# Moving second-attention mixes beside scores in TensorE's order

## The diff under test

A function goes over TensorE's finished list. For each second-attention score it looks at the places 1 behind, 1 ahead, 2 behind, 2 ahead and so on up to 4. At the first of them that holds a second-attention mix it stops: the mix is taken out and put directly behind or ahead of the score (on the side where it was), unless nothing stands between or a mix, a score, `proj` or `out` does. Only this list changes; the lists of the other engines, and the order in which the fills take their banks, are as before.

```diff
-PE_ORDER = in_order(FILLS_AT, FILLS_AT_OF, HEADS_ON_PE, HEADS_ON_PE_OF, PE_ONCE)
+def tiled_together(order, reach):
+
+    out = list(order)
+    is_f = lambda item, what: item[0] == what and not HEADS[item[1]].att
+    for score in [item for item in order if is_f(item, "score")]:
+        at = out.index(score)
+        for step in [d for n in range(1, reach + 1) for d in (n, -n)]:
+            to = at + step
+            if not 0 <= to < len(out) or not is_f(out[to], "mix"):
+                continue
+            between = out[min(at, to) + 1:max(at, to)]
+            if not between or any(item[0] in ("mix", "score", "proj", "out") for item in between):
+                break
+            item = out.pop(to)
+            out.insert(out.index(score) + (1 if step > 0 else 0), item)
+            break
+    return out
+
+
+PE_ORDER = tiled_together(in_order(FILLS_AT, FILLS_AT_OF, HEADS_ON_PE, HEADS_ON_PE_OF, PE_ONCE), 4)
```

## What the kernel has to compute

```python
h = tokens(x)                                   # 16x16 patches @ W + b, class token, positions: (64, 197, 192)
# first attention: 8 heads of 96
q, k, v = LN(h) @ w_q, LN(h) @ w_k, LN(h) @ w_v
h = h + softmax(q @ k.T / sqrt(96) + pos_bias) @ v @ w_o
# second attention: 12 heads of 64, query and key normalised per head
q, k, v = LN(h) @ qkv_w + qkv_b
o = softmax(LN64(q) / 8 @ LN64(k).T) @ v        # per head
h = h + (gates(h) * o) @ proj_w + proj_b        # 2 shared gates, top 2 of 10 routed gates
```

## The kernel as it stood

| | us |
|---|---|
| median of the timed runs | 596.5 (596.46 to 596.53) |
| the profiled execution: time / span | 596.14 / 594.3 |
| busy: TensorE matmul | 556.4 (94%) |
| busy: TensorE weight load | 479.6 (81%) |
| busy: ScalarE | 414.5 (70%) |
| busy: VectorE | 379.7 (64%) |
| busy: GpSimd | 261.2 (44%) |
| idle of TensorE ahead of L1516 (second-attention scores) | 4.9 |
| idle of TensorE ahead of L1553 (second-attention mixes) | 1.3 |

### Its profile

The page is one execution under the profiler, slowest core; times in us unless marked ns, Lnnn a source line. Parts: engine busy times, 40 slices in busy tenths (PEclk is TensorE's granted clock), DMA queues, the critical chain, the costliest instruction groups (busy, mean ns, idle before and its releaser), DMA issues.

```text
span 594.3 us, 12277 instructions; the slowest of 8 cores (590.0 to 594.3 us)
## 1 busy us (share of the span) xinstructions
PE 556.4 (94%) x3894; PEld 479.6 (81%) x3894; DVE 379.7 (64%) x1289; ACT 414.5 (70%) x1248; POOL 261.2 (44%) x240
## 2 busy tenths in 40 slices
PE   5866889999999999999999999999999999999687
PEld 4855878888898877987898778988898888977556
DVE  1734667876686557755785557676676668658651
ACT  3336836888678667788759767788768778885382
POOL 3006534743383337432563236333472348436341
PEclk8895999999999999999999899999999999999696
DMA  8699520030004000040004000030000000000000
GB/s 170 131 125 187 137 65 2 2 80 3 0 12 81 2 1 2 2 91 1 1 12 81 2 2 1 11 81 2 2 2 12 2 1 1 11 2 2 10 2 11
DMA packets 26721, 19.95 MB, mean 34 GB/s; under 512 B 10694, under 2 KB 26075, under 8 KB 26465
## 3 DMA queue, kind: packets, MB, share of 16 engines
q1 hardware_dynamic: 26657, 19.17, 16.1%
HBM read 17.75 MB, written 1.41 MB: 32 GB/s over the span
## 4 chain that ended last, share of the span: by engine, by line
PE 79%; ACT 6%; SPq 5%; DVE 4%; issue 3%; POOL 3%; DMA 1%; ACTq 0%; DVEq 0%
PE bank_q L1388 18%; PE bank_t L1527 9%; PE bank_q L1459 7%; PE bank_c L1542 7%; PE bank_s L1516 7%; PE bank_s L1505 6%; PE bank_c L1553 6%; PE bank_q L1366 5%; PE bank_q L1477 5%; PE bank_q L1395 5%; PE bank_q L1468 3%; ACT prob L1655 2%; ACT ximg L1692 1%; DMA late<-in_L_ffn_wg_w 1%; SPq L1244 1%
## 5 line engine op out<-in xcount | busy, mean ns | idle before, releaser
L2108 POOL TENSOR_TENSOR prob<-prob,rec 99x394 f32<-99x394 f32 x160 | 146.7, 922 | 215.0 <-DVE rec L2003 136.0
L1664 ACT ACTIVATE probt<-bank_t 99x396 f32<-99x396 f32 x160 | 77.4, 499 | 30.4 <-PE bank_t L1527 25.7
L2102 POOL TENSOR_TENSOR ss<-ss,eps_pow 99x12 f32<-99x12 f32 x32 | 73.8, 2313 | 43.2 <-DVE ss L1900 43.0
L1655 ACT ACTIVATE prob<-bank_s,negmax 99x197 f32<-99x197 f32 x192 | 79.3, 426 | 19.3 <-DVE negmax L1989 16.9
L1527 PEld LDWEIGHTS bank_t<-ident,prob 99*99 99x99 f32 x640 | 74.2, 171 | 14.0 <-issue 7.4
L1527 PE MATMUL bank_t<-ident,prob 99*99 99x99 f32 x640 | 82.9, 260 | 2.3 <-POOL prob L2108 2.2
L1989 DVE TENSOR_REDUCE negmax<-bank_s 99x2 f32<-99x394 f32 x96 | 51.7, 564 | 31.3 <-PE bank_s L1516 28.5
L1655 ACT ACTIVATE prob<-prob,negmax 99x197 f32<-99x197 f32 x128 | 57.4, 452 | 10.7 <-DVE negmax L1985 9.2
L1979 DVE CUSTOM_DVE_ANT_0 prob<-bank_s,dist 99x197 f32<-99x197 f32 x128 | 41.4, 361 | 23.3 <-PE bank_s L1505 11.5
L1642 ACT ACTIVATE late<-bank_q,aff 128x198 f32<-128x198 f32 x96 | 44.4, 520 | 15.3 <-PE bank_q L1468 14.7
L1542 PE MATMUL bank_c<-probt,values 99*96 99x198 f32 (+1 forms) x256 | 54.1, 335 | 0.6 <-ACT probt L1664 0.6
(11 more groups left out here) (143 smaller groups left out, 1267.1 us busy)
## 6 DMA issues: line engine op xcount, KB each, us to landing
ximg<-in_x SPq DMA_DIRECT2D x24, 196.0 KB, 4.0
ximg<-in_x SPq DMA_DIRECT2D x24, 189.0 KB, 4.7
qk<-in_L_ffn_qkv_w SPq DMA_DIRECT2D x1, 1152.0 KB, 12.6
dist<-dist_ext SPq DMA_DIRECT2D x7, 148.0 KB, 7.7
bqk<-in_L_ffn_qkv_b SPq DMA_DIRECT2D x1, 594.0 KB
out<-h1b SPq DMA_DIRECT2D x8, 74.2 KB
out<-h1b SPq DMA_DIRECT2D x8, 73.5 KB
dist<-in_L_tok_W SPq DMA_DIRECT2D x2, 288.0 KB, 3.9
```

Source lines behind the costliest of these rows:

```text
L1655: ins = nc.scalar.activation(prob[n % 4][:, r, 0:SEQ], a, ACT.Exp, bias=negmax[n % 4][:, r:r + 1], accum_out=psumr[n % 4][:, r:r + 1])
L1664: nc.scalar.activation(probt[n % PROBTS][:, :, :].rearrange("p a n -> p (a n)"), bank_t[n % BANKS_T][0:ROWS, 0:2 * COLS], ACT.Copy).then_i ...
L2102: nc.gpsimd.tensor_tensor(b, a, eps_pow[0:ROWS, 0:n], ALU.pow).then_inc(done, 1)
L2108: nc.gpsimd.tensor_tensor(pr, pr, rec[n % 4][:, :].unsqueeze(2).to_broadcast([ROWS, TILES, SEQ]), ALU.mult).then_inc(s_prob, 1)
```

## Timing with the edit

The kernel needs nearly the same time, 0.42% more.

The changed kernel takes 599.37 us in the median against 596.66 us for the kernel before on the same chips: ratio 1.0042, 95% interval 1.0033 to 1.0051. It is slower by 0.4%, about 2.5 us, where 1.9 us less was forecast. Medians are of all executions; the ratios, and the means of spans further down, leave out those in which a die ran at a lower clock.

The account below looks back on a forecast made before the run. TensorE was taken to bound the middle of the kernel; 16 pairs at 0.17 us save 2.7 us, less 0.8 us for waits, so 596.5 - 1.9 = 594.6 us, range 591.0 to 598.8, with 0.95 on within 2%.

Parts of the forecast that it names:

- TensorE sets the time in the middle of the kernel, so what it saves or waits is saved or lost at the end.: Between 400 and 500 us TensorE is busy 99.78 of 100 us; a nanosecond saved there shortens the kernel unless new waits appear.
- The 85 us given for the other engines: Between 400 and 500 us, engines other than TensorE were said to be busy for 85 us or less of 100.
- A score and a mix that become neighbours save 0.17 us.: In TensorE's list, each new pair drops one way in (0.09 us) and one way out (0.08 us) of partial-array work.
- 16 pairs.: Of 48 second-attention scores about one in three would gain a mix as neighbour; 16 x 0.17 = 2.7 us saved.
- 0.8 us taken back for waits, since TensorE waits little here.: Moved mixes may hand context and buffer late to ScalarE, or wait for its copy; 0.8 us off the 2.7 gained.
- The way to the other side: late mixes hold ScalarE's queue.: Scores and transposes behind late mixes wait 0.5 us at some 10 places, 5 us against 2.7 gained: 598.8 us.

## Review

### Why the prediction was wrong

The change moves second-attention mixes (values by probabilities) in TensorE's list so that they stand beside a second-attention score (queries by keys). The forecast was 594.6 us, 1.9 us less; the measurement is 599.37 us, 2.5 us more by the ratio of 1.0042.

The main cause: the mixes of two head pairs in image 5 are pulled forward to a place where their inputs are not ready. TensorE waits 0.95 and 0.73 us for ScalarE's copies of the transposed probabilities, and the fills (projections and transposes of activations, which share two PSUM banks) that the second mix had stood between then wait 0.9 us in all for those banks. Every later item of TensorE's list starts 2.3 us later for it. With the two moves left out the kernel stands at 1.0011 (0.9996 to 1.0026) of the one before; with them alone at 1.0062 (1.0042 to 1.0081); with them alone and two of ScalarE's copies placed sooner at 1.0015 (1.0003 to 1.0026).

- *TensorE sets the time in the middle of the kernel, so what it saves or waits is saved or lost at the end.* Right. In the stretch from 400 to 500 us its busy time fell from 99.78 to 97.74 us, and the items behind image 5 stayed late up to the end: 2.5 us at 505 us, 3.0 us at the last matmul, on the mean of eight cores. (The 85 us given for the other engines are TensorE's own weight loads, 85.13; the other engines had at most 74.49.)
- *A score and a mix that become neighbours save 0.17 us.* Right in size where it can be seen alone: in image 0, where nothing waited, moving one mix over one group of transposes took 0.17 us out of the stream (mean of eight cores). At no other place up to image 6 is a saving left in the starts; waits took it. The Trainium skill, TensorEngine Tiling (Array Packing), Key Properties, says that changing the tiling mode drains TensorE. The trace fits this: behind a mix 0.26 us pass from the last start to the next, whether full-size work or a score follows, and 0.16 us where another mix follows. Scores divide the array's rows and mixes its columns, so a pair still pays the switch in its middle; three switches remain of four.
- *16 pairs.* Too many: 12 mixes are moved. At 0.17 us each, an estimate from the one place, that is 2.0 us, not 2.7.
- *0.8 us taken back for waits, since TensorE waits little here.* This is the step that failed. TensorE's waits between 100 and 545 us grew by some 4.2 us, on the mean of eight cores, against some 1.7 us that the ten pairs made there save: 2.5 us more. That TensorE waited little showed that the list fitted the other engines' lists, not that there was room to move in it. The trace of before had the room of each mix in it: the copies for the mix of heads 2 and 3 in image 5 ended at 466.86 us, and the mix started at 467.01. 0.15 us was its whole reserve, and the move took it 1.05 us forward.
- *The way to the other side: late mixes hold ScalarE's queue.* The side was right and the mechanism was not. With only the five moves that make mixes later the kernel took 597.02 us against 597.10 (ratio 0.9997, 0.9978 to 1.0016). Nearly all of the loss is on the other kind: mixes made earlier, and the fills behind them.
- *Not thought of: an item between two fills covers the time in which a bank is emptied.* Taking it out made fills wait for a bank in image 0 (0.2 us), image 2 (0.4) and image 5 (0.9), and once this was seen without any wait of a mix: with the same scores and mixes made neighbours by moving the fills ahead, the kernel was still at 1.0053 (1.0032 to 1.0074), by four waits ahead of fills of 2.3 us in all. There the scores also came later, which held VectorE's copies that empty the banks.

What stays open is the rest of some 0.8 us that the traces put on images 0, 2 and 6. In image 6 one projection, moved ahead of its input, waits 0.5 us. The rest was not tested item by item, and its timed ratio, 1.0011, cannot be told from 1. Nor is it shown why image 5 alone was timed at 1.0062 and all moves together at 1.0042, though the traces put 2.3 and 3.1 us on them. Whether lists of the other engines made anew for this order would turn the 2.0 us of saved boundaries into time was not tried either.

### What to carry to other kernels

In a kernel where every engine runs a fixed list, a saving on the busiest engine by reordering is worth its price only item by item: for each moved item read from the trace when its inputs end and what it stood between, and compare that slack with the distance of the move. A busy share near 100% says that waits are absent in this order, and nothing of the next one. Where an item goes forward, its producers' places have to go forward too (two of ScalarE's copies placed sooner gave back 1.1 of the 2.3 us here); where it leaves the gap between two users of a small pool of buffers, the gap comes back as a wait.

### What the runs showed of the hardware

Gaps between TensorE's starts repeat to some nanoseconds (granted clock 1.00, nothing waited for, traces of before and after). From the last start of one group to the first of the next: transposes to transposes 0.088 us, transposes to a score or mix 0.181, a score to anything 0.257, a mix to anything but a mix 0.258, a mix to a mix 0.160. Inside a group of transposed probabilities behind a score or a mix the first interval is 0.165 us instead of 0.088. By these gaps two mixes side by side would save some 0.1 us more than a score and a mix do; that is an estimate, and no run tried it.

The granted clock of single cores fell in the kernel before at about 335 us, where TensorE of every core waits about 1.4 us for turned queries and keys. Busy time by stretch, core 0 and core 3 of the same execution:

```profile
core 0: us, PE busy (x) PEld busy (x) DVE busy (x) ACT busy (x) POOL busy (x), PEclk, DMA share, GB/s
330.00:345.00 15.00, 13.62 (x110) 11.28 (x106) 8.36 (x28) 11.94 (x34) 4.92 (x6) 1.00 0.01 2
```

```profile
core 3: us, PE busy (x) PEld busy (x) DVE busy (x) ACT busy (x) POOL busy (x), PEclk, DMA share, GB/s
330.00:345.00 15.00, 13.62 (x99) 11.32 (x99) 7.37 (x27) 10.34 (x32) 4.07 (x5) 0.89 0.01 2
```

Core 3 did 99 matmuls where core 0 did 110, at a mean granted clock of 0.89 instead of 1.00: part of the stretch at 1.2 GHz, after the same wait. It is 1.5 us behind from there on. Two cores of eight meet this in the trace of before (3 and 4), none in the trace after, and three where only image 5's mixes are moved (0, 4 and 7). So it is not what made the changed kernel slower; in these two traces it hides part of the loss.
